# The order of two semaphore waits ahead of ScalarE's exponential, in a two-layer cross-attention kernel

**Profile.** How to read it: one execution, slowest core, us unless ns; L and a number is a source line. 1 busy time by engine, 2 the same in 40 slices (tenths; PEclk the granted TensorE clock), 3 DMA queues, 4 the chain that set the end, 5 groups by cost and what they waited for, 6 DMA issues and landing times.

```text
span 2547.9 us, 50971 instructions
## 1 busy us (share of the span) xinstructions
PE 2478.7 (97%) x21057; PEld 944.1 (37%) x21057; DVE 2113.7 (83%) x2093; ACT 1936.6 (76%) x3561; POOL 86.2 (3%) x89
## 2 busy tenths in 40 slices
PE   9999999999999999997988999999999999999989
PEld 4433333333333333333443333333333333333343
DVE  6799999999999999724358999999999999999044
ACT  4388888888888888873321888888888888888921
POOL 4200000000000000001000000000000000000000
PEclk8799999999999999997985999999999999999989
DMA  4311111111110000021001000000000000000000
GB/s 172 114 38 40 39 40 40 39 40 39 40 40 31 29 29 30 6 101 53 4 24 50 20 30 30 30 30 30 30 30 30 30 30 30 30 30 9 2 1 9
DMA packets 38323, 93.53 MB, mean 37 GB/s; under 512 B 5604, under 2 KB 17032, under 8 KB 37832
## 3 DMA queue, kind: packets, MB, share of 16 engines
q1 hardware_dynamic: 36568, 89.87, 10.1%
q10 hardware_dynamic: 1520, 0.37, 0.1%
HBM read 73.18 MB, written 15.74 MB: 35 GB/s over the span
## 4 chain that ended last, share of the span: by engine, by line
PE 92%; DVE 6%; DMA 1%; ACT 1%; issue 0%; ACTq 0%; POOL 0%; DVEq 0%; POOLq 0%
PE ps L1177 34%; PE ps L1133 28%; PE ps L1158 15%; DVE m_part L846 5%; PE ps L1292 4%; PE ps L1300 3%; PE ps L1089 1%; PE ps L1057 1%; PE ps L1190 1%; PE ps L1123 1%; PE ps L1312 1%; DMA w_att<-in_wq 0%; ACT probs L666 0%; PE ps L1268 0%; PE ps L1098 0%
## 5 line engine op out<-in xcount | busy, mean ns | idle before, releaser
L846 DVE TENSOR_REDUCE m_part<-ps 128x2 f32<-128x1024 f32 (+1 forms) x1664 | 1944.2, 1185 | 131.3 <-PE ps L1158 115.2
L666 ACT ACTIVATE probs<-ps 128x512 f32<-128x512 f32 (+1 forms) x3264 | 1761.4, 595 | 273.3 <-PE ps L1133 159.0
L1177 PE MATMUL ps<-probs,v_all 128*9 128x256 f32 x13056 | 1010.8, 381 | 1.5 <-ACT o_raw L646 0.3
L1133 PE MATMUL ps<-q_ring,k_ring 35*128 35x512 f32 x3264 | 866.0, 497 | 0.3
L1158 PE MATMUL ps<-k_ring,q_ring 33*128 33x512 f32 (+1 forms) x3328 | 718.6, 409 | 25.6 <-DVE m_part L846 22.7
L1133 PEld LDWEIGHTS ps<-q_ring,k_ring 35*128 35x128 f32 x3264 | 344.5, 183 | 708.4 <-ACT probs L666 622.3
L1177 PEld LDWEIGHTS ps<-probs,v_all 128*9 128x9 f32 x13056 | 194.2, 88 | 572.6 <-ACT probs L666 503.3
L1158 PEld LDWEIGHTS ps<-k_ring,q_ring 33*128 33x128 f32 x3328 | 347.0, 191 | 89.5 <-DVE m_part L846 74.8
L620 ACT ACTIVATE v_all<-ps 128x512 f32<-128x512 f32 (+1 forms) x26 | 15.2, 584 | 86.1 <-PE ps L1089 86.1
L719 ACT ACTIVATE probs<-ps,b_col 128x512 f32<-128x512 f32 x32 | 20.2, 683 | 66.9 <-PE ps L1292 66.9
L876 DVE RECIPROCAL den_t<-den_t 128x256 f32<-128x256 f32 x2 | 3.5, 1753 | 78.2 <-DMA o_t<-o_raw 78.2
(11 more groups left out here) (145 smaller groups left out, 641.6 us busy)
## 6 DMA issues: line engine op xcount, KB each, us to landing
k_ring<-k_parts SPq DMA_DIRECT2D x372, 96.0 KB
k_ring<-k_parts SPq DMA_DIRECT2D x124, 112.2 KB
big<-in_mask_t SPq DMA_DIRECT2D x10, 640.0 KB, 11.8
k_parts<-k_ring SPq DMA_DIRECT2D x12, 512.0 KB, 3.1
k_parts<-big SPq DMA_DIRECT2D x12, 512.0 KB, 3.1
q_ring<-q_parts SPq DMA_DIRECT2D x120, 32.0 KB
big<-in_w SPq DMA_DIRECT2D x1, 2048.0 KB, 9.5
ctx_t<-in_w SPq DMA_DIRECT2D x1, 2048.0 KB, 9.4
```

Source lines behind the costliest of these rows:

```text
L666: A(probs[0:k, n % PSLOTS, HALF * half:HALF * half + HALF], ps[0:k, e_bank(unit), :], ACT.Exp, scale=SCALE).then_inc(sem(f"exp_done{l}"), 1)
L846: V.tensor_reduce(m_part[:, h % 2, :, p, c], mx(n % 2)[:, :, 0:chunk_w[c]], AX.X, ALU.max).then_inc(sem(f"mx_done{l}"), 1)
L1133: pe.matmul(bank, k_ring[row:row + ROWS_EXP, koff:koff + P], q_ring[row:row + ROWS_EXP, qoff:qoff + HALF], start=not masked, stop=True).th ...
L1177: mm = pe.matmul(ps[32 * g:32 * g + VW, 7, 0:QGW], v_all[:, t, h, :], probs[:, n % PSLOTS, QGW * g:QGW * g + QGW], start=(t == 0), stop=(t ...
```

**Starting point.**

| what | value |
|---|---|
| time, median of three runs | 2549.92 us (2549.12 to 2550.63) |
| span of the profiled execution | 2547.9 us |
| TensorE matmul busy | 2478.7 us (97%) |
| VectorE busy | 2113.7 us (83%) |
| ScalarE busy | 1936.6 us (76%) |
| chain that ended last | TensorE 92%, VectorE 6%, ScalarE 1% |
| exponentials (line 666) | 3264, 595 ns each; 273.3 us of idle time before them, 159.0 of it ended by the scores' matmuls |

**Computes.**

```python
qh = (q @ Wq.T + bq).reshape(b, t, h, d).transpose(0, 2, 1, 3)
kh = (k @ Wk.T + bk).reshape(b, -1, h, d).transpose(0, 2, 1, 3)
vh = (v @ Wv.T + bv).reshape(b, -1, h, d).transpose(0, 2, 1, 3)
attn = jax.nn.softmax(jnp.einsum('bhtd,bhsd->bhts', qh, kh) * scale, axis=-1)
out = jnp.einsum('bhts,bhsd->bhtd', attn, vh)
...
x = x + jnp.tanh(g_xattn[0]) * _L0_xattn_ref(_layernorm(x, axis=-1), ctx_1024, ctx_1024, ...)
x = x + jnp.tanh(g_ffn[0]) * _L0_ffn_ref(_layernorm(x, axis=-1), ...)
x = x + jnp.tanh(g_xattn[1]) * _L1_xattn_ref(ctx_1024, ctx_1024, _layernorm(x, axis=-1), mask, ...)
x = x + jnp.tanh(g_ffn[1]) * _L1_ffn_ref(_layernorm(x, axis=-1), ...)
```

**Modification.** The even half's exponential has two waits, one for the probability slot and one for its scores. They are written in the other order. Both are still passed before the exponential; the odd half has the scores' wait alone.

```diff
                 t, half = u // 2, u % 2
                 k, n = width(t), h * NT + t
+                act.wait_ge(sem(f"scored{l}"), SCORE_AT[unit] + 1)
                 if half == 0 and n >= PSLOTS:
                     act.wait_ge(sem(f"pv_done{l}"), n - PSLOTS + 1)
-                act.wait_ge(sem(f"scored{l}"), SCORE_AT[unit] + 1)
                 A(probs[0:k, n % PSLOTS, HALF * half:HALF * half + HALF], ps[0:k, e_bank(unit), :], ACT.Exp,
                   scale=SCALE).then_inc(sem(f"exp_done{l}"), 1)
```

**Predicted.** Attention was taken as ScalarE, TensorE and VectorE in lockstep, about 1.23 us a step, with VectorE's 1.22 us reduction as floor. Shorter holds, 816 x 0.02 = 16 us, were put at 14: 2536 us, range 2512 to 2551.

**Effect.** Run time went down by 1.2%.

The changed kernel takes 2525.23 us (median of six runs, 2521.71 to 2535.31); the kernel before, timed beside it, 2551.17 us. The ratio is 0.9884, with a 95% interval of 0.9865 to 0.9904: faster by 1.2%, some 26 us where 14 were forecast.

What follows compares the result with a forecast made beforehand.

Steps and rivals of the forecast that it cites:

- The cost of the order: Attention's even exponentials: the second wait costs 0.06 us, so they should start that much sooner, 1632 times, 98 us in all.
- the experts' activation: Sign that order matters: it waits for TensorE first, a slot second, and starts 0.20 us after its weight load, like one-wait units.
- only a part reaches the end: Attention steps: little of the 98 us from earlier even exponentials reaches the end; gain put at 14 us.
- the hold of the second scores: Scores pair on TensorE: 0.52 us instead of 0.50 in some steps, held for the bank; 816 x 0.02 = 16 us.
- The floor: VectorE's full-width reduction takes 1.22 us (two in a row 2.45), so an attention step can hardly fall below that.
- The way to a slower time: Even exponentials start 0.03 us later if the queue must pass the first-written binding wait before issue: 2599 us; slower 0.07.
- the loop: Even exponential frees the bank for the next step's second scores, through ScalarE and TensorE; it takes a later start one for one.

**Why the prediction was right in direction and half in size.**

**The main cause.** The kernel is 1.2% faster (2551.17 to 2525.23 us) because the even exponential starts 0.53 us after its scores instead of 0.59 to 0.60, so the score bank that it frees no longer holds up the second score matmul of the next step. The scores' busy time fell by 25.1 us (866.0 to 840.9) with each matmul unchanged at 497 ns, and a head takes 63.53 us instead of 64.38, about 27 us over 32 heads. That the bank is the way was shown on ordinary steps (1.15 to 1.37 us long, 300 to 900 us into the run): with the even exponential cut to half its columns, the old order's became as short as the new order's (1.217 us against 1.216), and the two orders then differed by 0.05 us per head; with the odd exponential cut instead, which relieves ScalarE equally, they stayed at 1.230 us.

**The cost of the order was read rightly.** The prediction compared the first head's step 5, without the slot wait, with step 6, with it (0.54 and 0.60 us from scores to exponential), and took the experts' activation, which has its waits in the other order, as a sign that the wait that ends last, the binding one, is free if written first. After the change step 6 has 0.53. The compiled program gives the reason: the wait written first stays on the activation, the other is a lone wait instruction ahead of it. The lone wait must not be the one that binds.

**That only a part reaches the end was right; its size was not.** The prediction took the hold of the second scores as 0.02 us in every other step, 816 x 0.02 = 16 us, and rounded down to 14. In steady steps every other pair of scores lasts 0.53 us against 0.50, not 0.52, and ordinary steps average 1.2302 us before and 1.2160 after. They are 424 of the 475 steps there, so some 1457 of all 1632, and 0.0142 x 1457 = 20.7 us. Steps of special shape, at the changes of head and where the raw scores are narrow, gave the rest of the 27. The mis-sized term is the hold, read off one pair.

**The floor was wrong.** The prediction held that a step could hardly fall below the 1.22 us that a reduction lasts. Reductions that queue follow more closely than that. In the changed kernel four that queue behind a change of head, and then five in steady steps:

```profile
498.78 4.62 DVE L846 TENSOR_REDUCE m_part<-ps 128x2 f32<-128x1024 f32 x4
...
518.95 6.10 DVE L846 TENSOR_REDUCE m_part<-ps 128x2 f32<-128x1024 f32 x5
```

The four start (4.62 - 1.23) / 3 = 1.13 us apart, the five (6.10 - 1.23) / 4 = 1.22 apart, as TensorE's steps give them work. Reductions did not stop the gain. What keeps a free step at 1.216 us was not tested; the end of the even exponential does not, for with it cut to half the step stayed at 1.215 to 1.217 in either order.

**The way to a slower time named the right danger in the wrong order.** It said that a binding wait written first must be passed before the activation is issued, and put 0.03 us on that, which no row shows. It is the wait written last that stands alone here, and it costs 0.06. The prediction also priced the loop one for one. With one more wait behind the scores' wait exponentials started 0.076 us later again, ordinary steps grew by only 0.033 us, and the kernel took 2609.26 us: a hold in one step shortens the next, so somewhat under half of a delay reaches the time.

**What to carry to other kernels.**

Where an instruction has two waits, find out which one the compiled program leaves on it, and let that be the wait that ends last; a wait long satisfied cost nothing here as a lone instruction in front. A start that comes late on an engine with idle time still costs if its end frees a buffer that the bottleneck needs: look for pairs of the bottleneck's instructions that overlap less in every other step. Size such a hold over many steps, and do not expect the whole of a delay in the time where a held step gives the next one more room: here somewhat under half of it arrived.

**What the runs showed of the hardware.**

With the binding wait as a lone instruction ahead of the activation, exponentials started 0.06 us later than with it on the activation (0.533 to 0.593 us after the start of their scores). A second lone wait, long satisfied, between that one and the activation cost 0.076 us more (0.669). A satisfied lone wait ahead of an activation that carries the binding wait cost nothing measurable: 63.53 us per head with it and without. Full reductions on VectorE are recorded with 1.23 us each and start 1.13 us apart when they queue. TensorE's clock was not part of the gain: the mean granted clock was 0.968 in the profiled runs of before and after, and 1.00 between 300 and 900 us in both.
